# A two-layer graph attention kernel: another order of TensorE's work in the main loop, and another split of each group's finish

**Trace summary.** The page is one execution under the profiler, slowest core; times in us unless marked ns, Lnnn a source line. Parts: engine busy times, 40 slices in busy tenths (PEclk is TensorE's granted clock), DMA queues, the critical chain, the costliest instruction groups (busy, mean ns, idle before and its releaser), DMA issues.

```text
span 352.3 us, 5561 instructions; the slowest of 8 cores (349.0 to 352.3 us)
## 1 busy us (share of the span) xinstructions
PE 305.5 (87%) x1929; PEld 88.8 (25%) x1929; DVE 286.2 (81%) x548; ACT 208.6 (59%) x365; POOL 170.1 (48%) x250
## 2 busy tenths in 40 slices
PE   3341497999999999999999999999989998998990
PEld 2110121223222222222232222222222222422340
DVE  3691395489999799989989998997999899789815
ACT  0020364578658676667767677676757865776730
POOL 8870000020337754848675585846466685734001
PEclk9999999899999999999999999999999999999996
DMA  7999999999999995799499779930000000000000
GB/s 178 183 169 169 196 178 177 167 198 172 175 171 168 160 178 110 127 156 164 101 159 162 134 132 153 166 77 3 0 1 2 0 2 1 2 0 1 2 0 15
DMA packets 6489, 37.94 MB, mean 108 GB/s; under 512 B 746, under 2 KB 1150, under 8 KB 2238
## 3 DMA queue, kind: packets, MB, share of 16 engines
q0 software_dynamic: 4608, 33.56, 57.3%
q1 hardware_dynamic: 1854, 4.04, 4.4%
HBM read 71.01 MB, written 0.14 MB: 202 GB/s over the span
## 4 chain that ended last, share of the span: by engine, by line
PE 49%; DVE 23%; issue 12%; DMA 9%; ACT 3%; POOL 2%; another core or an unknown queue 1%; POOLq 0%; DVEq 0%; ACTq 0%
PE acc L1292 23%; DVE score L902 15%; PE sums L1305 10%; DMA edges<-in_adj_dram 9%; PE score L1271 7%; PE sums L1243 3%; ACT probs L582 2%; PE acc L1262 2%; DVE u_wide L876 1%; PE acc L1326 1%; DVE u_whole L868 1%; DVE heights L861 1%; PE acc L1378 1%; DVE heights L857 1%
## 5 line engine op out<-in xcount | busy, mean ns | idle before, releaser
L902 DVE SCALAR_TENSOR_TENSOR score<-s_row,nd_col,edges 128x512 f32<-128x512 f32 x288 | 225.0, 827 | 26.7 <-ACT probs L582 23.9
L582 ACT ACTIVATE probs<-score,d_col 128x512 f32<-128x512 f32 x288 | 181.1, 689 | 75.8 <-PE score L1271 75.6
L1292 PE MATMUL acc<-probs,values 128*64 128x512 f32 x576 | 141.9, 612 | 0.0
L1305 PE MATMUL sums<-probs,den_ones 128*9 128x512 f32 x576 | 70.8, 605 | 0.0
L1271 PE MATMUL score<-u_rows,ones_b 32*128 32x512 bf16 x288 | 53.9, 392 | 9.6 <-DVE score L902 8.3
L1292 PEld LDWEIGHTS acc<-probs,values 128*64 128x64 f32 x576 | 35.3, 137 | 59.1 <-issue 48.1
L384 POOL DMA_DIRECT2D edges<-in_adj_dram x32 | 18.0, 571 | 50.0 <-DVE score L902 49.2
L1271 PEld LDWEIGHTS score<-u_rows,ones_b 32*128 32x128 bf16 x288 | 13.5, 91 | 87.3 <-DVE score L902 54.5
L1243 PE MATMUL sums<-edges,guard_weights 128*8 128x512 bf16 x192 | 14.3, 418 | 12.2 <-DMA edges<-in_adj_dram 9.7
L436 POOL TENSOR_TENSOR tmp_a<-value_sum,dens 128x256 f32<-128x256 f32 x7 | 6.6, 936 | 37.7 <-issue 20.0
L641 ACT COPY sums_sb<-sums 128x512 f32<-128x512 f32 x11 | 6.5, 591 | 22.1 <-PE sums L1243 19.2
(11 more groups left out here) (208 smaller groups left out, 281.2 us busy)
## 6 DMA issues: line engine op xcount, KB each, us to landing
edges<-in_adj_dram POOLq DMA_DIRECT2D x32, 1024.0 KB, 27.2
s_row<-far_rows_dram SPq DMA_DIRECT2D x5, 256.0 KB, 3.4
values<-in_entities_dram SPq DMA_DIRECT2D x1, 1024.0 KB, 7.2
x<-in_nodes_dram SPq DMA_DIRECT2D x1, 640.0 KB, 18.0
nodes_T_sb<-in_nodes_T_dram SPq DMA_DIRECT2D x3, 128.0 KB, 11.6
x<-in_nodes_dram SPq DMA_DIRECT2D x1, 256.0 KB, 11.8
x<-in_nodes_dram SPq DMA_DIRECT2D x1, 128.0 KB, 17.5
out_dram<-values SPq DMA_DIRECT2D x1, 128.0 KB, 1.7
```

The lines of the kernel that those rows point to most:

```text
L582: nc.scalar.activation(probs[:, k % PROBS, :], score[k % BANKS][:, :], ACT.Exp, bias=d_col[:, layer_of(n), jt:jt + 1], scale=BIG).then_inc ...
L902: dve.scalar_tensor_tensor(out=score[k % BANKS][:, :], in0=s_row[:, n % 2, :], scalar=nd8_col[:, layer_of(n), jt:jt + 1], in1=edges[:, edg ...
L1292: ins = pe.matmul(acc[m % 2][h:h + HALF, :], values[layer_of(n)][:, jt, :], probs[:, k % PROBS, :], start=k < first_step(m) + 2, stop=k >= ...
L1305: last = pe.matmul(sums[q * QUAD:q * QUAD + WINDOWS + 1, :], den_ones[:, :], probs[:, (b * QUADS + q) % PROBS, :], start=b * QUADS == firs ...
```

**Old kernel.**

- time, median of 3 runs: 354.36 us (352.58 to 354.79)
- profiled execution, its own time: 354.4 us
- its span on the slowest core: 352.3 us
- TensorE matmul busy: 305.5 us (87%)
- VectorE busy: 286.2 us (81%)
- ScalarE busy: 208.6 us (59%)
- GpSimd busy: 170.1 us (48%)
- uses, L1292, x576: 141.9 us
- counts, L1305, x576: 70.8 us
- masks, L1271, x288: 53.9 us
- scores, L902, x288: 225.0 us, 827 ns each
- exponentials, L582, x288: 181.1 us, 689 ns each

**Computes.**

```python
def layer0(item_embs, entity_embs, adj, W, a):
    Wh, We = item_embs @ W, entity_embs @ W
    scores = (Wh @ a1)[:, None] + (We @ a2)[None, :]
    e = jnp.where(scores > 0, scores, 0.2 * scores)
    e = jnp.where(adj > 0, e, -9e15)
    return jax.nn.elu(softmax(e, axis=1) @ entity_embs + item_embs)

def layer1(h, adj, W, a):
    Wh = h @ W.T
    e = jax.nn.leaky_relu((Wh @ a1)[:, None] + (Wh @ a2)[None, :], negative_slope=0.2)
    return jax.nn.elu(softmax(jnp.where(adj > 0, e, -9e15), axis=1) @ Wh)

x = layernorm(x + layer0(x, entity_embs, adj, W0, a0))
x = layernorm(x + layer1(x, adj, W1, a1))
```

**Modification.** In groups 0 to 7 TensorE's loop over eight steps goes four masks, four uses, four counts, twice, instead of masks in batches of 3, 3 and 2. Where the guard's sums are made in halves, the second half moves from the end of the first eight steps to behind the first uses of the next eight. The row u is spread at step 28 in every group and copied at step 31. The finish of a group leaves GpSimd in part: the two cuts of the ELU and the squares with their sum go to ScalarE, mean and variance to VectorE, and the sum of the keys is joined once at the end. Both diffs are cut: what is left out declares semaphores and tiles, renumbers the row sums, and moves ScalarE's call for the guard weights.

```diff
@@ -52,22 +52,22 @@
 
     TURN_AT, KEEP_ATTENDED_AT, KEEP_DEN_AT, TURN_DEN_AT = 4, 8, 8, 8
     LATE = (0, 1, G - 1)
-    DEN_AT = 17
+    DEN_AT = 15
     GUARD_SUMS_AT, KEEP_SUMS_AT, TURN_GUARD_AT = 16, 20, 20
-    GUARD_AT = (17, 24)
+    GUARD_AT = (20, 24)
     S_AT, KEEP_S_AT = (16, 24), (20, 28)
-    U_AT, KEEP_U_AT = (24, 28), (27, 31)
+    U_AT, KEEP_U_AT = (28, 28), (31, 31)
     SUM_AT = 4
-    OWN_ROWS_AT, OWN_AT = 17, 19
-    EXP_NEG_AT, LATER_EXP_NEG_AT = 28, 25
-    WEIGHTS_AT, LATER_WEIGHTS_AT = 16, 14
+    OWN_ROWS_AT, OWN_AT = 16, 18
+    CUT_AT, EXP_NEG_AT = 21, 22
+    SQUARES_AT = 27
+    WEIGHTS_AT = 14
     OTHERS_AT = (9, 12, 15, T + 10, T + 12, T + 13, T + 14, T + 16, T + 17, T + 18, T + 20, T + 21, T + 22)
     NEAR = 3
     TURN_ROWS_AT, KEEP_ROWS_AT = 0, 2
-    ROWS_AT = (2, 7, 12)
-    LATER_ROWS_AT = (T - 1, 4, 9)
+    ROWS_AT, VAR_AT, KEYS_AT, LAST_KEYS_AT = 26, 3, 9, 8
     LAST_ACC_AT, LAST_DEN_AT = 2, 4
-    LAST_ROWS_AT, LAST_AT = (T - 1, 3, 7), 9
+    LAST_AT = 9
     LAST_EXP_NEG_AT, LAST_SQUARES_AT, LAST_WEIGHTS_AT = 8, 10, 14
     LAST_SUMS_AT, LAST_KEEP_SUMS_AT, LAST_TURN_AT, LAST_GUARD_AT = 12, 16, 16, 19
 
...
@@ -431,6 +437,10 @@
             def attend(g):
 
                 here, to = x[:, queries_at(g), :], values[1][:, queries_at(g), :]
+                pool.wait_ge(attended_made, g + 1)
+                pool.tensor_tensor(tmp_b[:, :, :], attended[:, g % 2, :, 0:F],
+                                   attended[:, g % 2, :, F:], ALU.add).then_inc(pool_step, 1)
+                steps[0] += 1
                 pool.wait_ge(den_made, g + 1)
                 pool.wait_ge(sum_kept, 1)
                 mine(pool.tensor_tensor(tmp_a[:, :, :], over(value_sum[:, 0, :], GT),
@@ -438,51 +448,48 @@
                 pool.tensor_tensor(tmp_a[:, :, :], tmp_a[:, :, :], here, ALU.add
                                    ).then_inc(pool_step, 1)
                 steps[0] += 1
-                mine(pool.tensor_tensor(tmp_b[:, :, :], attended[:, g % 2, :, 0:F],
-                                        attended[:, g % 2, :, F:], ALU.add))
                 mine(pool.tensor_tensor(tmp_b[:, :, :], tmp_b[:, :, :], wide(dens[:, 2, :]), ALU.mult))
                 pool.tensor_tensor(tmp_b[:, :, :], tmp_b[:, :, :], tmp_a[:, :, :], ALU.add
                                    ).then_inc(neg_made, 1)
-                pool.wait_ge(neg_made, g + 1)
-                mine(pool.tensor_scalar(to, tmp_b[:, :, :], LARGE, 0.0, ALU.min, ALU.max))
+                pool.wait_ge(relu_made, g + 1)
                 mine(pool.tensor_tensor(to, to, here, ALU.add))
                 pool.wait_ge(neg_exped, g + 1)
-                mine(pool.tensor_scalar(tmp_a[:, :, :], tmp_a[:, :, :], 1.0, 0.0, ALU.min, ALU.max))
                 pool.tensor_tensor(to, to, tmp_a[:, :, :], ALU.add).then_inc(rows_ready, 1)
 
             def normalise(g):
 
-                to, at = values[1][:, queries_at(g), :], rows_of(g)
-                pool.wait_ge(rows_ready, at + 1)
-                pool.wait_ge(rows_summed, at + 1)
-                mine(pool.tensor_scalar(stats[:, 1, :], stats[:, 0, :], 1.0 / F, 0.0, ALU.mult, ALU.add))
-                mine(pool.tensor_tensor(to, to, wide(stats[:, 1, :]), ALU.subtract))
-                summed(pool.tensor_tensor(tmp_b[:, :, :], to, to, ALU.mult), at + 2)
-                mine(pool.tensor_scalar(stats[:, 3, :], stats[:, 2, :], 1.0 / F, EPS, ALU.mult,
-                                        ALU.add))
-                mine(pool.tensor_tensor(stats[:, 1, :], stats[:, 3, :], half_neg[:, :], ALU.pow))
-                pool.tensor_tensor(to, to, wide(stats[:, 1, :]), ALU.mult).then_inc(normed, 1)
+                to = values[1][:, queries_at(g), :]
+                pool.wait_ge(group_var_made, g + 1)
+                pool.tensor_tensor(stats[:, 5, :], stats[:, 4, :], half_neg[:, :], ALU.pow
+                                   ).then_inc(pool_step, 1)
+                steps[0] += 1
+                mine(pool.tensor_tensor(to, to, wide(stats[:, 1, :]), ALU.add))
+                pool.tensor_tensor(to, to, wide(stats[:, 5, :]), ALU.mult).then_inc(normed, 1)
                 pool.wait_ge(normed, g + 1)
 
             def add_keys(g):
 
-                rows, two = values[1][:, queries_at(g), :], halves[:, GT:GT + 2, :]
-                mine(pool.tensor_tensor(two, rows[:, 0:2, :], rows[:, 2:4, :], ALU.add))
+                rows = values[1][:, queries_at(g), :]
...
@@ -640,9 +646,29 @@
                     act.wait_ge(sums_turned, at)
                 nc.scalar.copy(sums_sb[:, :, :], by_tile(rows[:, :])).then_inc(sums_kept, 1)
 
+            def cut(n):
+
+                act.wait_ge(neg_made, n + 1)
+                nc.scalar.activation(tmp_a[:, :, :], tmp_b[:, :, :], ACT.Relu, scale=-1.0
+                                     ).then_inc(neg_cut, 1)
+                nc.scalar.activation(values[1][:, queries_at(n), :], tmp_b[:, :, :], ACT.Relu
+                                     ).then_inc(relu_made, 1)
+
             def exp_neg(n):
-                act.wait_ge(neg_made, n + 1)
-                nc.scalar.activation(tmp_a[:, :, :], tmp_b[:, :, :], ACT.Exp).then_inc(neg_exped, 1)
+
+                act.wait_ge(neg_cut, n + 1)
+                nc.scalar.activation(tmp_a[:, :, :], tmp_a[:, :, :], ACT.Exp, scale=-1.0
+                                     ).then_inc(neg_exped, 1)
+
+            def square(n, t):
+
+                act.wait_ge(group_mean_made, n + 1)
+                act.wait_ge(relu_made, n + 1)
+                ins = nc.scalar.activation(tmp_b[:, t, :], values[1][:, queries_at(n), :][:, t, :],
+                                           ACT.Square, scale=0.125, bias=stats[:, 2, t:t + 1],
+                                           accum_out=stats[:, 3, t:t + 1])
+                if t == GT - 1:
+                    ins.then_inc(group_squared, 1)
 
             def exp_last(m):
                 act.wait_ge(neg_made, min(m, G) + 1)
@@ -691,10 +717,14 @@
                     keep_sums(guard=n + 1)
                 if n == 0 and jt == SUM_AT + QUADS:
                     keep_sum()
-                if n >= 2 and jt == (WEIGHTS_AT if n < G - 1 else LATER_WEIGHTS_AT if n < G else LAST_WEIGHTS_AT - 1):
+                if n >= 2 and jt == (WEIGHTS_AT if n < G else LAST_WEIGHTS_AT - 1):
                     make_weights1(n - 2)
-                if 0 < n < G and jt == (EXP_NEG_AT if n < G - 2 else LATER_EXP_NEG_AT):
+                if 0 < n < G and jt == CUT_AT:
+                    cut(n - 1)
+                if 0 < n < G and jt == EXP_NEG_AT:
                     exp_neg(n - 1)
+                if 0 < n < G and SQUARES_AT <= jt < SQUARES_AT + GT:
+                    square(n - 1, jt - SQUARES_AT)
                 if n == G:
                     if jt == LAST_EXP_NEG_AT:
                         exp_last(G - 1)
...
-                to = (stats[:, 0, :], stats[:, 2, :], d_col[:, 1, queries_at(g)],
-                      s_col[:, queries_at(G)])[which]
+                to = (stats[:, 0, :], d_col[:, 1, queries_at(g)], s_col[:, queries_at(G)])[which]
                 dve.tensor_reduce(to, rows, AX.X, ALU.add).then_inc(rows_summed, 1)
 
+            def mean_of_rows(g):
+
+                dve.wait_ge(rows_summed, rows_of(g) + 1)
+                dve.tensor_scalar(stats[:, 2, :], stats[:, 0, :], -0.125 / F, None, ALU.mult
+                                  ).then_inc(group_mean_made, 1)
+                step(dve.tensor_scalar(stats[:, 1, :], stats[:, 0, :], -1.0 / F, None, ALU.mult))
+
+            def var_of_rows(g):
+
+                dve.wait_ge(group_squared, g + 1)
...
@@ -1180,14 +1223,18 @@
                 if jt == 0:
                     guards = guard(n + 1) if n < G else last_results()
                     dens_ahead = denominators(n - 1) if 0 < n < G else iter(())
-                rows_at = ROWS_AT if n < G - 1 else LATER_ROWS_AT if n < G else LAST_ROWS_AT
-                if n >= 2 and jt in rows_at[0 if n < G - 1 else 1:]:
-                    sum_rows(n - 2, rows_at.index(jt))
-                if n in (G - 2, G - 1) and jt == T - 1:
+                if 0 < n < G and jt == ROWS_AT:
                     sum_rows(n - 1, 0)
+                if 0 < n < G and jt == ROWS_AT + 1:
+                    mean_of_rows(n - 1)
+                if n >= 2 and jt == VAR_AT:
+                    var_of_rows(n - 2)
+                if n >= 2 and jt == (KEYS_AT if n < G else LAST_KEYS_AT):
+                    sum_rows(n - 2, 1)
                 if n == OWN_GROUP + 2 and jt == OWN_ROWS_AT:
-                    sum_rows(OWN_GROUP, 3)
+                    sum_rows(OWN_GROUP, 2)
                 if jt >= DEN_AT:
+                    next(dens_ahead, None)
                     next(dens_ahead, None)
                 if n < G and jt >= due(GUARD_AT, n):
                     next(guards, None)
@@ -1455,17 +1502,21 @@
             spread_u(0)
             for k in range(0, G * T, 2 * QUADS):
```

(65 more changed lines are left out.)

**Forecast.** TensorE was taken to bind in groups 1 to 7; 3.6 + 0.7 - 1.3 = 3.0 us lost in five groups, 15 us, less 3 to 5 given back, was put at +9 to +10: 363 us, range 353 to 371.

**Effect.** Run time went up by 22.9%.

The changed kernel takes 436.52 us (431.76 to 437.6, 4 runs), the kernel before 354.58 us beside it: a ratio of 1.229, 95% interval 1.223 to 1.235. That is 82 us slower, more than nine times the loss that was forecast and far outside the range.

What follows compares the result with a forecast made beforehand.

Steps and rivals of the forecast that it cites:

- TensorE binds, and a hole in its queue sets the time: Groups 1 to 7: TensorE, busy 31.38 of 32 us from 180 to 212 us, sets the time by queue order and holes.
- The guard's second half behind four uses makes a hole of about 3.6 us: Groups 2 to 6: sums behind masks 8 to 11 and uses 4 to 7 idle TensorE about 3.6 us each.
- ScalarE and VectorE hold back what stands behind a waiting row: Groups 2 to 6: ScalarE's copy of the sums, ahead of probability 8, starts 1.94 + 1.04 us after the masks.
- Net 3.0 us lost in five groups, and the other groups give 3 to 5 us back: 3.6 + 0.7 - 1.3 us in five groups, 15 us; other groups, absorbed stalls and less GpSimd work return 3 to 5.
- The uses behind the hole at their usual 1.94 us: Groups 2 to 6: four uses were priced at 1.94 us; without today's small stalls, fewer batches might win, near 349 us.
- Four mask batches fewer per group give 1.3 us: Masks in two batches per eight steps, not three; each batch holds the queue about 0.32 us, saving about 1.3 per group.
- Less work on GpSimd gives something back: The shorter finish relieves GpSimd, 21.55 us busy and off the path, and perhaps VectorE; part of 3 to 5 us returned.
- u copied right ahead of the masks: 0.6 to 0.8 us a group: The row at step 28 stands directly ahead of the next masks, which wait for its copy: 0.6 to 0.8 us per group.

**Why the prediction was wrong.**

The prediction said 363 us, about 9 us slower. It had one hole of 3.6 us (a stretch in which TensorE runs no use or count) in each of groups 2 to 6, whose guard sums are made in two halves, and gains in the other groups. Measured were 436.5.

The main cause, by the runs, is TensorE's new order. With the old loop put back in the changed kernel it took 356.65 us beside 356.59 for the kernel before; with the new loop alone in the kernel before it took 409.71. In the old order most of the side work (the turns, the spreads, the first half of the guard's sums) stood ahead of a group of four uses; in the new one it stands behind it, and ScalarE's and VectorE's next steps wait for it in their own order. The guard's sums in one piece, in groups 1 and 7, kept their place; their turn did not. With the side work put back ahead of the uses, and four of every eight counts with it, the ratio fell from 1.229 to 1.056; the share of those counts was not tested. The new finish costs nothing with the old loop (ratio 1.001), but 28 us on top of the new loop, and 22 of them went when the denominators were read at step 17 again instead of 15.

Point by point:

- *TensorE binds, and a hole in its queue sets the time.* Right. Its idle time ahead of masks went from 9.6 to 54.9 us, while VectorE and GpSimd had less work than before.
- *The guard's second half behind four uses makes a hole of about 3.6 us.* Right in place, chain and size: in group 4 ScalarE is idle for 3.56 us ahead of its copy, and the uses come 4.0 us after mask 12 instead of 0.32, a hole of 3.7 us. But moving that half ahead of the masks alone gave only 15 of 82 us: in group 4 the slow uses came one batch later instead, 3.55 us of them.
- *ScalarE and VectorE hold back what stands behind a waiting row.* This was used for one row of one engine and not for the others. At step 8 ScalarE's probability 8 was ready to run and stood behind the copy. The same holds for VectorE at step 15, where the denominators now wait for a turn that stands behind the hole and the four slow uses: idle for 5.36 us in group 4, with the next scores behind that row. Reading the denominators at step 17 again gave 22 us, though more of it in groups 1 and 7 (7.1 and 6.6 us) than in groups 2 to 6 (7.4 together). The Trainium skill says in "PSUM — Partial Sum Buffer", section "Engine vs sequencer instructions", that the queues of ScalarE, VectorE and GpSimd are strict first in, first out, and that TensorE's matmuls start in program order. The waits of 3.56 us on ScalarE and 5.36 us on VectorE agree.
- *Net 3.0 us lost in five groups, and the other groups give 3 to 5 us back.* This is the step that failed: the sum priced one wait, and put at nothing the wait of VectorE for its denominators, the slow clock behind a hole, and any loss in groups 1 and 7. Groups 2 to 6 grew by 7.4 to 9.9 us each. Groups 1 and 7, which have no halves and were counted as winners, grew most, by 16.6 and 14.3 us. (The sum is also off by itself: 15 less 3 to 5 us is 10 to 12, not 9 to 10, which matters little here.) Groups 1 and 7 make the guard's sums in one piece at step 16, and VectorE's row for them, at step 24, waits for a turn behind masks, uses and counts. In group 1 of the changed kernel, by the timeline's brackets, ScalarE is idle for 5.91 us ahead of copying these sums and VectorE for 7.85 us ahead of reading them turned:

```profile
107.29 0.59 ACT L647 COPY sums_sb<-acc 128x512 f32<-128x512 f32 x1 [5.91 <-PE acc L1290]
...
111.89 0.29 DVE L857 TENSOR_REDUCE found<-acc 128x32 f32<-128x128 f32 x1 [7.85 <-PE acc L1309]
```

Part of both waits comes from further ahead. With the denominators read at step 17 they are 1.91 and 3.34 us in the same group, since masks 16 to 19 then go in together and the uses and guard sums behind them take 2.9 us less at full clock:

```profile
105.05 0.59 ACT L647 COPY sums_sb<-acc 128x512 f32<-128x512 f32 x1 [1.91 <-PE acc L1290]
...
109.65 0.29 DVE L857 TENSOR_REDUCE found<-acc 128x32 f32<-128x128 f32 x1 [3.34 <-PE acc L1309]
```

- *The uses behind the hole at their usual 1.94 us.* The sum left the clock out. They took 3.68 us, the turn 1.12 instead of 0.66 and the counts of eight steps 2.29 instead of 1.91 behind it: 1.74 + 0.46 + 0.38 = 2.6 us in group 4, on top of a hole of 3.7. That is the granted clock, 0.61 in that stretch and 1.00 in all of groups 1 to 7 before; it fell after a stretch in which TensorE ran single masks with pauses between them (2.90 of 5 us busy). Over the kernel the uses were busy for 14.0 us more, 664 ns each instead of 612. The counts' 5.4 us are another matter: with the side work put back, the counts still in fours took 604 ns each and were busy for 76.4 us, against 71.0 with the old loop, so it is mainly the split into fours. The Trainium skill, "TensorE: Matmul & The Clock Gate", Part 1, says that the throttled clock of 1.2 GHz is the default and that activity releases it to 2.4. The factor of 1.9 in the uses agrees.
- *Four mask batches fewer per group give 1.3 us.* The batches did get cheaper (50.1 us busy instead of 54.6, side work ahead of the uses in one kernel and the old loop in the other, same finish), but the time rose by about 20 us, and with it the time of the counts by 5.4. With five banks VectorE can be one score ahead of a batch of four, and TensorE's idle time ahead of masks was 23.6 us instead of 9.9. In groups 3 to 5 fours cost 1.3 us each, in groups 1 and 7 5.2 and 6.6. That the banks are what sets these numbers, and not the counts in fours, was argued and not tested by itself.
- *Less work on GpSimd gives something back.* It does not: with the finish alone GpSimd was busy for 140.8 instead of 170.1 us, and the ratio was 1.001, with an interval from 0.998 to 1.003. The score took 826 ns there, from 827.
- *u copied right ahead of the masks: 0.6 to 0.8 us a group.* About right where it was read: in group 4 of the changed kernel the masks wait 0.68 us for it:

```profile
248.72 0.39 PE L1318 MATMUL score<-u_rows,ones_b 32*128 32x512 bf16 x4 [0.68 <-ACT u_rows L619]
```

Still open is what the remaining part of groups 1 and 7 is made of when the side work stands ahead of the uses (39.5 and 39.4 us, from 34.3 and 32.8 with the old loop). In group 1 VectorE is then idle for 4.53 us ahead of reading the turned guard sums, with the old loop for 0.88; why is not shown. Their denominators were still read at step 15, which cost 7 us there in the new order, but the two were not tried together. Nor was the clock's share isolated by a run; the 2.6 us in group 4 and the 2.9 us in group 1 are read from rows.

**What to carry to other kernels.**

When work moves behind something in one engine's queue, list every row of the other engines that waits for it, and for each what stands behind it in that engine's own order: here putting such work back, with half of the counts, gave some 60 of 82 us, and moving the obvious piece back alone gave 15. A hole in TensorE's queue can cost itself and then the slow clock behind it, in the stretch shown another 2.6 us behind one of 3.7. And a batch that takes four of five buffers leaves its producer one step of lead, so saving issue slots on a full engine is worth trying only where the producer has lead to spare.

**What the runs showed of the hardware.**

TensorE's granted clock fell although it was never idle for long. In the changed kernel it ran the second half of the guard's sums, then single masks at 219.93, 222.07, 222.74 and 223.39 us with pauses of 1.76 us and less between them. The next four uses took 3.68 us instead of 1.94, and the granted clock of the next 7 us was 0.61. Counts of four steps at a time took 1.05 us, of eight 1.91: the split alone costs 0.19 us for each eight steps. And waits in series do not add up simply: one constant on VectorE, changed by two steps, gave 22 us with the new loop around it, while all of the finish, that constant among it, cost nothing with the old one.
